# A graph network on one core: the sheaf layer's node tables from one combined product, worked bank by bank, with part of the first edge block's gathers moved into the same stage

## What was changed

The weights of the table stage are loaded during the last convolution stage, W1 and W2 in transposed order, element by element. In the table stage the three weight matrices are multiplied with each other first, while the nodes are turned, so that one product per chunk gives the whole table row. Turning, product, eviction and layout go by PSUM bank of four chunks, and ScalarE shares the evictions. GpSimd scatters a bank's four chunks when that bank's rows are laid out; the tables are stored in two parts; the heads are gathered ahead of the last two banks' scatters; and 16 of the first block's 32 source gathers follow in this stage, 8 ahead of the heads' store and 8 behind it. The buffer of these gathers and its indices live across both stages; the sheaf stage then begins with the other 16.

```diff
-            sm.load(sp, lambda: load_conv_weights(sp, io, keep["conv"][(l + 1) % 2], l + 1, weighted) if l < 3 else None)
             if l < 3:
+                sm.load(sp, lambda: load_conv_weights(sp, io, keep["conv"][(l + 1) % 2], l + 1, weighted))
                 sp.wait_ge(weighted, 16 * CONV_LOADS)
+            else:
+                sm.load(sp, lambda: load_table_weights(sp, io, keep["tab"], weighted))
+                sp.wait_ge(weighted, 16 * TAB_LOADS)
 
         @block.gpsimd
...
+TAB_LOADS = 10
+AHEAD = 2
+def table_weights(ctx, nc):
+    def sb(name, shape):
+        return ctx.enter_context(nc.sbuf_tensor(f"tab_{name}", shape, F32))
+    return {"w1": sb("w1", [F, D4]), "w2": sb("w2", [F, H16]), "mix": sb("mix", [F, 2 * H16 + F])}
+def load_table_weights(sp, io, w, weighted):
+    for d in range(D4):
+        lo = H16 * d
+        sp.dma_start(w["w1"][lo:lo + H16, :], io["L2_gnn_W1"][:, d:d + 1].rearrange("a b -> b a").to_broadcast([H16, D4]), allow_slow_non_contiguous=True).then_inc(weighted, 16)
+        sp.dma_start(w["w2"][lo:lo + H16, :], io["L2_gnn_W2"].rearrange("a b -> b a"), allow_slow_non_contiguous=True).then_inc(weighted, 16)
+    sp.dma_start(w["mix"][:, 0:H16], io["mlp1_T"][0:F, :]).then_inc(weighted, 16)
+    sp.dma_start(w["mix"][:, H16:2 * H16], io["mlp1_T"][F:2 * F, :]).then_inc(weighted, 16)
+class SheafFirst:
+    def __init__(self, ph):
+        self.got_s = ph.sb("got_s1", [P, TB, WS])
+        self.st_src = ph.sb("st_src1", [P, SB, 4], I32)
+        self.got, self.staged = ph.sem("got1"), ph.sem("staged1")
+    def stage(self, dve, keep):
+        dve.tensor_copy(self.st_src[:, :, :].rearrange("p i k -> p k i"),
+                        keep["src"][:, :].rearrange("p (k t) -> p k t", k=4)[:, :, 0:SB]).then_inc(self.staged, 1)
+    def gather(self, pool, dram, lo, hi):
+        pool.wait_ge(self.staged, 1)
+        for i in range(lo, hi):
+            for k in range(4):
+                pool.indirect_dma_start(
+                    self.got_s[:, 4 * i + k, :], None, dram["sheaf_src"],
+                    bass.IndirectOffsetOnAxis(self.st_src[:, i, k:k + 1].bitcast(U32), 0)).then_inc(self.got, 16)
 def sheaf_tables_phase(nc, io, dram, keep):
...
-            sp.wait_ge(copied, 4)
-            sp.dma_start(chunked(dram["sheaf_src"]), src_tab[:, :, :]).then_inc(stored, 16)
-            sp.dma_start(chunked(dram["table_dst"]), dst_tab[:, :, :]).then_inc(stored, 16)
-            sp.wait_ge(stored, 32)
+            lo = 4 * SPLIT
+            sp.wait_ge(tabled, SPLIT)
+            sp.dma_start(chunked(dram["table_dst"], 0, P * lo), dst_tab[:, 0:lo, :]).then_inc(stored, 16)
+            sp.dma_start(chunked(dram["sheaf_src"], 0, P * lo), src_tab[:, 0:lo, :]).then_inc(stored, 16)
+            sp.wait_ge(tabled, NG)
+            sp.dma_start(chunked(dram["table_dst"], P * lo), dst_tab[:, lo:NC, :]).then_inc(stored, 16)
+            sp.dma_start(chunked(dram["sheaf_src"], P * lo), src_tab[:, lo:NC, :]).then_inc(stored, 16)
+            sp.wait_ge(stored, 64)
...
-            pool.wait_ge(copied, 4)
-            spread_to_edges(pool, dram, keep, dst_tab, heads, stored, spread)
+            def scatter(c):
+                pool.indirect_dma_start(dram["spread"], bass.IndirectOffsetOnAxis(keep["first_idx"][:, c:c + 1].bitcast(U32), 0),
+                                        dst_tab[:, c, :], None).then_inc(spread_in, 16)
+
+            for g in range(NG):
+                if g == NG - 2:
+                    pool.wait_ge(stored, 64)
+                    pool.indirect_dma_start(heads[:, :], None, dram["table_dst"],
+                                            bass.IndirectOffsetOnAxis(keep["head_idx"][:, 0:1].bitcast(U32), 0)).then_inc(heads_in, 16)
+                pool.wait_ge(tabled, g + 1)
+                for c, _m in GROUPS[g]:
+                    scatter(c)
+            first.gather(pool, dram, 0, AHEAD)
+            pool.wait_ge(spread_in, 16 * NC)
+            pool.wait_ge(heads_in, 16)
+            pool.dma_start(dram["spread"][0:EP, :].rearrange("(q e) f -> q e f", q=4)[:, 0, :], heads[0:4, :]).then_inc(spread_in, 16)
+            first.gather(pool, dram, AHEAD, 2 * AHEAD)
+            pool.wait_ge(spread_in, 16 * (NC + 1))
...
-            for c in range(NC):
-                ins = pe.transpose(pt[0:F, P * c:P * c + P], keep["x"][:, c, :], keep["ident"][:, :])
-            ins.then_inc(turned, 1)
-            pe.wait_ge(loaded, 16 * 10)
-            pe.wait_ge(dv, 2)
-            for n, (weight, of) in enumerate(((w1x[:, :, :].rearrange("p k f -> p (k f)"), xT), (w2x[:, :], yT))):
-                pe.wait_ge(copied, n + 1)
-                for k in range(0, NP, 512):
-                    m = min(512, NP - k)
-                    ins = pe.matmul(pt[0:F, k:k + m], weight, of[:, k:k + m], start=True, stop=True)
-                ins.then_inc(mm, 1)
-            pe.wait_ge(copied, 3)
-            for c in range(NC):
-                ins = pe.matmul(pt[:, P * c:P * c + 2 * H16 + F], zT[:, P * c:P * c + P], mix[:, :], start=True, stop=True)
-            ins.then_inc(mm, 1)
+            for g in range(NG):
+                for j, (k, _m) in enumerate(GROUPS[g]):
+                    ins = pe.transpose(pt[0:F, g, P * j:P * j + P], keep["x"][:, k, :], keep["ident"][:, :])
+                ins.then_inc(turned, 1)
+                if g == 2:
+                    pe.wait_ge(built, 1)
+                    pe.matmul(pt[0:F, 7, 0:WIDE], w2x[:, :, :].rearrange("p k f -> p (k f)"), weights["mix"][:, :], start=True, stop=True).then_inc(combined, 1)
+                if g == 4:
+                    pe.wait_ge(built, 2)
+                    pe.matmul(pt[0:F, 7, P:P + WIDE], w1x[:, :, :].rearrange("p k f -> p (k f)"), both[:, :], start=True, stop=True).then_inc(combined, 1)
+            pe.wait_ge(built, 3)
+            for g in range(NG):
+                pe.wait_ge(odd if g % 2 else even, g // 2 + 1)
+                for j, (k, _m) in enumerate(GROUPS[g]):
+                    ins = pe.matmul(pt[:, g, P * j:P * j + WIDE], xT[:, P * k:P * k + P], full[:, :], start=True, stop=True)
+                ins.then_inc(made, 1)
...
+            for g in range(NG):
+                out, chunks, n = result(g)
+                act.wait_ge(made, g + 1)
+                act.activation(dst_tab[:, chunks, 0:H16], out[:, :, H16:2 * H16], ACT.Copy)
+                act.activation(src_tab[:, chunks, 0:2 * H16], out[:, :, 0:2 * H16], ACT.Copy).then_inc(halved, 1)
...
+            first.stage(dve, keep)
...
+            turned_out(1)
+            dve.wait_ge(combined, 1)
+            dve.tensor_copy(both[:, :], pt[0:F, 7, 0:WIDE]).then_inc(built, 1)
+            turned_out(3)
+            dve.wait_ge(combined, 2)
+            dve.tensor_copy(full[:, :], pt[0:F, 7, P:P + WIDE]).then_inc(built, 1)
+            turned_out(5)
             dve.wait_ge(rooted, 1)
             s.do(dve.reciprocal(keep["dis"][:, :], root[:, :]))
-            dve.wait_ge(mm, 3)
-            out = pt[:, 0:NC * P].rearrange("p (c f) -> p c f", f=P)
-            dve.tensor_copy(src_tab[:, :, 0:2 * H16], out[:, :, 0:2 * H16])
-            dve.tensor_tensor(src_tab[:, :, 2 * H16:WS], out[:, :, 2 * H16:WS], keep["dis"][:, :].rearrange("p (c o) -> p c o", o=1).to_broadcast([P, NC, F]), ALU.mult)
-            dve.tensor_copy(dst_tab[:, :, 0:H16], out[:, :, H16:2 * H16])
-            dve.tensor_copy(dst_tab[:, :, H16:2 * H16], out[:, :, 0:H16]).then_inc(copied, 1)
+            for g in range(NG):
+                out, chunks, n = result(g)
+                dve.wait_ge(halved, g + 1)
+                dve.tensor_tensor(src_tab[:, chunks, 2 * H16:WS], out[:, :, 2 * H16:WS],
+                                  keep["dis"][:, chunks].rearrange("p (c o) -> p c o", o=1).to_broadcast([P, n, F]), ALU.mult)
+                dve.tensor_copy(dst_tab[:, chunks, H16:2 * H16], out[:, :, 0:H16]).then_inc(tabled, 1)
 def sheaf_phase(nc, io, dram, keep):
...
-        got_s = [ph.sb(f"got_s{r}", [P, TB, WS]) for r in range(RING)]
-        st_src = [ph.sb(f"st_src{u}", [P, SB, 4], I32) for u in range(2)]
+        first = keep["first_block"]
+        got_s = [first.got_s if r == 1 else ph.sb(f"got_s{r}", [P, TB, WS]) for r in range(RING)]
+        st_src = [first.st_src if u == 1 else ph.sb(f"st_src{u}", [P, SB, 4], I32) for u in range(2)]
...
-                for i in range(SB):
+                for i in range(2 * AHEAD if is_block(n, 1) else 0, SB):
                     for k in range(4):
...
-            stage(0, 1)
+            dve.sem_inc(staged, 1)
...
-            sheaf_tables_phase(nc, io, dram, keep)
-            sheaf_phase(nc, io, dram, keep)
+            with phase(nc, "sg") as first_block:
+                keep["first_block"] = SheafFirst(first_block)
+                sheaf_tables_phase(nc, io, dram, keep)
+                sheaf_phase(nc, io, dram, keep)
```

(49 more changed lines are left out.)

## What the kernel has to compute

```python
xr = x.reshape(n, D, H)                          # D = 4, H = 16
xt = jnp.einsum('ndf,dk->nkf', xr, W1)
xt = jnp.einsum('ndf,fg->ndg', xt, W2)
...
xf = xt.reshape(n, D * H)
xi = xf[col]
xj = xf[row]
cat_ve = jnp.concatenate([xi, xj], axis=-1)
cat_ue = jnp.concatenate([xj, xi], axis=-1)
Fve = _householder(_mlp(cat_ve, mlp1_w, mlp1_b, mlp2_w, mlp2_b))
Fue = _householder(_mlp(cat_ue, mlp1_w, mlp1_b, mlp2_w, mlp2_b))
xjr = xj.reshape(-1, D, H)
msg = jnp.einsum('eka,ekb,ebh->eah', Fve, Fue, xjr)
msg = msg * (dis[col] * dis[row])[:, None, None]
agg = jax.ops.segment_sum(msg.reshape(-1, D * H), col, num_segments=n)
```

## The kernel as it stood

| what | value |
|---|---|
| time, median of 3 | 4136.4 us (4128.84 to 4138.24) |
| profiled execution, its own time | 4134.32 us |
| its span in the profile | 4132.5 us |
| busy share: PE, DVE, ACT, POOL | 68%, 72%, 31%, 47% |
| table stage, first to last instruction | 2632.1 to 2721.2 us of the span |
| first and last start of a sheaf gather | 2726.6 and 3737.1 us |

### One profiled run, no edit

One profiled execution on the slowest core, in us unless ns is written; L12 is line 12 of the kernel. 1 busy time (PEld: TensorE's weight loads), 2 busy tenths in 40 slices (PEclk: granted clock), 3 DMA queues, 4 the chain that ended last, 5 costly groups with the idle time before them and its releaser, 6 DMA issues. The chain is left out here.

```text
span 4132.5 us, 61567 instructions
## 1 busy us (share of the span) xinstructions
PE 2815.5 (68%) x19315; PEld 2045.5 (49%) x19315; DVE 2993.9 (72%) x5272; ACT 1274.8 (31%) x2116; POOL 1959.6 (47%) x2041
## 2 busy tenths in 40 slices
PE   1365555655534777899999999716676667776397
PEld 1243333433312444566666666415566656666265
DVE  8477777787524799867677677436878777787897
ACT  0111111111111576645455455201111111111386
POOL 6677777777750144200100011077777777771300
PEclk9867777787655799999999999756778878787698
DMA  5367766676622688544344244054656565662253
GB/s 203 85 157 175 175 171 171 159 174 169 156 57 97 252 323 307 207 173 152 113 156 155 109 156 155 1 92 79 120 110 120 113 118 110 120 120 56 92 202 117
DMA packets 735930, 596.91 MB, mean 144 GB/s; under 512 B 484833, under 2 KB 675102, under 8 KB 712278
## 3 DMA queue, kind: packets, MB, share of 16 engines
q1 hardware_dynamic: 462404, 389.89, 33.4%
q0 software_dynamic: 62080, 138.85, 12.2%
q10 hardware_dynamic: 211282, 66.03, 6.6%
HBM read 393.96 MB, written 200.61 MB: 144 GB/s over the span
## 5 line engine op out<-in xcount | busy, mean ns | idle before, releaser
L523 POOL DMA_INDIRECT ms_got_s<-table_src,ms_st_src x782 | 798.1, 1021 | 249.0 <-issue 238.2
L1822 POOL DMA_INDIRECT sh_got_s<-sheaf_src,sh_st_src x782 | 773.5, 989 | 243.3 <-issue 237.7
L1043 PE MATMUL c_pa<-c_esT,c_v 128*64 128x128 f32 (+1 forms) x5000 | 400.9, 287 | 79.1 <-DVE c_esT L1114 61.6
L1100 DVE CUSTOM_DVE_ANT_0 c_xs<-c_pa,c_logs 128x1024 f32<-128x1024 f32 (+1 forms) x400 | 379.7, 967 | 85.1 <-PE c_pa L1312 46.0
L2004 PE MATMUL sh_pin<-ident,sh_term 128*128 128x128 f32 x3200 | 414.7, 297 | 26.3 <-DVEq L1920 26.3
L2004 PEld LDWEIGHTS sh_pin<-ident,sh_term 128*128 128x128 f32 x3200 | 412.1, 214 | 28.3 <-DVEq L1920 28.3
L1233 POOL TENSOR_SCALAR c_variance<-c_moments 128x1 f32<-128x1 f32 x100 | 76.5, 765 | 684.3 <-DVE c_moments L1467 684.1
L1043 PEld LDWEIGHTS c_pa<-c_esT,c_v 128*64 128x64 f32 (+1 forms) x5000 | 277.8, 138 | 219.1 <-issue 119.2
L1025 PE MATMUL c_pa<-ident,c_xs 128*128 128x128 f32 x2500 | 375.6, 290 | 3.7 <-DVE c_res L1421 2.9
L1309 PE MATMUL c_pa<-c_kT,c_q_st 64*128 64x512 f32 (+1 forms) x800 | 342.9, 544 | 31.4 <-DVE c_peaks L1100 30.3
L653 PE MATMUL ms_pc<-ms_hot_l,ms_hot_x 128*125 128x256 bf16 (+1 forms) x1408 | 208.1, 309 | 199.0 <-DVE ms_hot_l L557 198.5
(11 more groups left out here) (377 smaller groups left out, 5114.9 us busy)
## 6 DMA issues: line engine op xcount, KB each, us to landing
c_logs<-logs SPq DMA_DIRECT2D x75, 1562.5 KB, 6.4
prefix<-ms_sums SPq DMA_DIRECT2D x44, 1792.0 KB
logs<-c_logs SPq DMA_DIRECT2D x25, 1562.5 KB, 9.7
at_logs<-logs SPq DMA_DIRECT2D x25, 1562.5 KB
runs<-ms_out_t ACTq DMA_DIRECT2D x200, 128.0 KB
sh_cont<-cont SPq DMA_DIRECT2D x100, 256.0 KB
sums<-sh_out_t ACTq DMA_DIRECT2D x100, 256.0 KB
ms_seq<-in_dst_seq SPq DMA_DIRECT2D x200, 64.1 KB
```

Of the source, the lines that this page charges most:

```text
L523: pool.indirect_dma_start(got_s[u][:, i, q, :], None, dram["table_src"], bass.IndirectOffsetOnAxis(st_src[u][:, i, q:q + 1].bitcast(U32), ...
L1043: ins = pe.matmul(self.pa[lo:lo + F, 7, 0:P], self.v[0:m, k, :], self.esT[0:m, k, :], start=(k < 2), stop=(k >= NC - 2), tile_position=(0, ...
L1100: dve.tensor_tensor_reduce(xs[:, lo:lo + m], scores(b, lo, m), logs[:, lo:lo + m], 1.0, -3e38, ALU.add, ALU.max, self.peaks[:, b:b + 1]).t ...
L1822: pool.indirect_dma_start(got_s[r][:, 4 * i + k, :], None, dram["sheaf_src"], bass.IndirectOffsetOnAxis(st_src[u][:, i, k:k + 1].bitcast(U ...
```

## On the chip

New time over old: 0.9895, so faster.

| | before | changed | ratio, 95% interval |
|---|---|---|---|
| median | 4132.6 us | 4087.05 us (4082.02 to 4093.13) | 0.9895 [0.9879, 0.9911] |
| profiled execution, span | 4132.5 us | 4091.2 us | |

The median before is now of four executions (4136.4 us was that of the first three). The kernel is 45.6 us faster; 47 were forecast. GpSimd's sheaf gathers now stand under four names, by ring buffer and index tile; the groups by line answer to the earlier trace rows.

A forecast was written before the change was run, and what follows sets the result against it. The prediction took GpSimd's gathers to bound the sheaf stage. Its terms, 44 us from the first scatter plus 4 from hidden landings minus 1.5 for a barrier, about 47 us, gave 4089 us, between 4076 and 4105.

The forecast's parts named there:

- GpSimd bounds the sheaf stage, read from 5.6 us of idle time put down to another engine: Sheaf stage: GpSimd issues 782 gathers at 1.30 us each; starting its chain earlier ends the stage earlier by the same amount.
- The first scatter 44 us earlier: Table stage: first scatter at 2642 instead of 2686.2 us, after 5.3 us turning, 1.8 us product, about 2.5 us evictions and hand-overs.
- The moved gathers cost GpSimd the same in either stage, and only hidden landings gain, 4 us: Between table and sheaf stages: 16 moved gathers stay 1.30 us each; hiding the heads' and their store's landing gains 4 us.
- One more barrier, 1.5 us back: The gathers' semaphores end in a barrier of their own, which gives back about 1.5 us.
- VectorE could take some of it back, but the margin holds: Sheaf stage: VectorE lays out the third block's indices 56 us after the start; GpSimd asks at 62 us, a thin margin.
- The slower side: 1,280 small pieces of weights delay the last convolution stage by 61 us: Element-wise W1 and W2 loads pile up on one DMA engine: about 4151 us; chance of a slower kernel 0.04.

## Looking back

### Why the prediction was right

The main cause of the 45.6 us (ratio 0.9895 [0.9879, 0.9911]; 53.8 us, 0.9879 [0.9864, 0.9894], when the kernel was run again beside the old one) is that GpSimd's first scatter starts 46 us earlier. GpSimd issues the scatters and then the 782 sheaf gathers with almost no wait, so whatever starts that chain earlier ends the sheaf stage earlier. With the old table stage put back (three full products and evictions, and its own loads of the weights) and the new order of heads and gathers kept, the first scatter fell back to 54.0 us behind the turning of the nodes and the kernel took 4134.7 us against 4134.8 before: nothing was left of the gain in the time.

That the total came within 1.4 us of the 47 forecast is in part luck. The mechanism held, but the terms missed by one to two microseconds each, in both directions, the 2.3 us that went again behind the last gather were not in the sum, and the same kernel gained 53.8 us in its second set of executions.

*GpSimd bounds the sheaf stage, read from 5.6 us of idle time put down to another engine.* Right. With 10.2 us of gathers added to GpSimd alone, ahead of the stage, the last sheaf gather came 9.7 us later, counted from the first turning in each trace (12.3 against a second trace of the changed kernel). An engine with slack would have caught that up over 1,000 us. In the times these 10 us don't show clear of the noise (4093.0 us); the reading rests on the trace.

*The first scatter 44 us earlier.* It was 46.1: 54.0 us behind the turning before, 7.9 after. The terms came out so: 5.4 us of turning with the combined weights beside it (5.3 forecast), 1.2 us to the first bank's eviction (1.8 forecast), 1.3 us of evictions and hand-overs (2.5 estimated). One of the two short terms has a cause that was not foreseen: the same 50 matmuls of the last product took 6.3 us instead of 11.0, at a granted clock of 0.91 instead of 0.50. In a second trace of the changed kernel the clock rose later, the turning took 6.0 us, and the first scatter started 8.5 us behind its beginning.

*How much of it is the order by bank.* The prediction did not split it. With the scatters held until all seven banks were laid out the first scatter started 4.6 us later (13.1 against 8.5 us behind the turning); the kernel took 4091.3 us against 4083.2 on the same chip, with intervals that overlap. So of the 46 us at the first scatter about 41 come from the products and full evictions that are gone, and 5 from starting behind the first bank. In the 41 are ScalarE's share of the evictions and the earlier loads of the weights, which no run separates; in the trace before, VectorE waited for these loads until 2638.3, 0.8 us past the end of the turning, so they are about 1 us of it; the scatters' own 32 us are on GpSimd in either order and are not saved.

*The moved gathers cost GpSimd the same in either stage, and only hidden landings gain, 4 us.* Right in kind. Up to the 17th gather the trace shows 3 us more gain than at the first scatter. With the 16 gathers moved back the kernel took 4086.4 us, ratio 0.9881 [0.9865, 0.9898], and its last gather came 3.7 us later behind the turning (6.3 against the second trace of the changed kernel); the time can't resolve that. That the move of 16 gathers, 20 us of GpSimd's work, is worth no 20 us is shown by this run.

*One more barrier, 1.5 us back.* From VectorE's last scan to the first gather of the next stage it was 13.2 us before and 13.6 after: 0.4 us, an over-estimate. In the first trace the tail from the last gather to that scan was also 2.3 us longer (76.3 and 78.6 us), in the second trace of the changed kernel not at all (76.3).

*VectorE could take some of it back, but the margin holds.* Right. VectorE laid out the third block's indices 56 us after the sheaf stage's first gather, as forecast, and GpSimd asked for them 66 us after it; the forecast had 62, from a mean of 1.30 us a gather, and the 48 gathers there took 1.37. With all 32 gathers of the first block moved ahead the margin was gone: VectorE's part of GpSimd's idle time ahead of the gathers grew from 6.0 to 20.3 us, and the kernel took 4101.2 us, ratio 0.9911 [0.9891, 0.9932]. All 32 ahead are worse than 16, because the barrier then holds VectorE's first block back: the third block's indices were laid out 142 us behind the first turning instead of 123, while GpSimd had its second block done no later.

*The slower side: 1,280 small pieces of weights delay the last convolution stage by 61 us.* It did not happen. SyncE's queue had 1,184 packets more, and the stage took 291.5 us instead of 292.4 up to the first turning.

What stays open is how much the new order of heads and gathers is worth by itself: with the old products kept it was nothing in the time and 6.8 us in the trace; with only the gathers moved back the trace showed 3.7 to 6.3 us. The first turning, ahead of which little is changed, begins anywhere from 2629.8 to 2639.0 us in the traces, and the intervals of the ratios are 4 to 9 us wide to either side, so no time here resolves less.

### What to carry to other kernels

Find the engine whose queue never waits, and price a change by the moment at which that engine's chain begins; work moved within its queue is worth only the waits that it hides. Two linear maps with nothing between them are one map, and multiplying small weights first can take whole passes of product and eviction off the path. Before more work is moved ahead of a barrier, ask what the other engines begin behind it: here 16 gathers brought no new wait, and 32 brought 14 us of it by the trace.

### What the runs showed of the hardware

TensorE's clock differed in the same product. The windows of the turning, of the standstill behind it and of the three products show it before, then those of the turning and of the one product after; columns are the window, its length, the busy time and count of PE, PEld, DVE, ACT and POOL, the granted clock as a share of full speed, and DMA.

```profile
2632.10:2638.60 6.50, 5.31 (x25) 4.26 (x25) 0.60 (x5) 1.51 (x2) 0.00 (x0) 0.61 0.03 2
2638.60:2642.10 3.50, 0.00 (x0) 0.00 (x0) 3.45 (x1) 0.00 (x0) 0.00 (x0) 0.78 0.00 0
2642.10:2653.10 11.00, 10.89 (x14) 2.95 (x14) 0.00 (x0) 0.00 (x0) 0.00 (x0) 0.50 0.00 0
2656.60:2667.60 11.00, 10.92 (x14) 3.01 (x14) 0.01 (x1) 0.00 (x0) 0.00 (x0) 0.50 0.00 0
2671.10:2682.20 11.10, 10.98 (x50) 10.74 (x50) 0.23 (x2) 0.00 (x0) 0.00 (x0) 0.50 0.00 0
```

```profile
2636.60:2642.10 5.50, 5.40 (x29) 3.89 (x29) 2.90 (x10) 3.17 (x5) 0.00 (x0) 0.65 0.00 0
2642.10:2648.50 6.40, 6.30 (x51) 6.06 (x50) 3.74 (x13) 2.68 (x14) 3.05 (x3) 0.91 0.13 22
```

Before, the clock rose from 0.50 (1.2 GHz) to 1.00 (2.4 GHz) about 5 us into the turning, near its end, and was back at 0.50 at 2641 while TensorE stood still for VectorE's eviction. Each of the three products then kept TensorE busy for 11 us, and all three ran at 0.50 throughout. After, the clock rose 3.7 us into the turning, the product followed with no pause of a microsecond, and it ran at 1.00 until 2647, then at 0.50 to its end, 0.91 on average. So in these traces the high clock came with the turning, and the new product was fast because it stood right behind it; during none of the old products did it rise. The Trainium skill, "TensorE: Matmul & The Clock Gate", section "Part 1: The HAM clock gate", says that "the default state is throttled, and activity releases the throttle"; the turning agrees with that, the three old products, 11 us of activity each at 0.50, do not. The gain is 0.6 us here on the path to the first scatter, an estimate (1.2 us for the first bank, where the old rate gives 4/25 of 11.0, 1.8). No run separates the clock from the rest of the change.

A gather on GpSimd, 0.94 us for most, took up to 2.9 us beside some VectorE work. Timeline of the changed kernel early in the sheaf stage:

```profile
2711.94 1.38 DVE L1937 COPY sh_got_s<-src_tab 128x2400 f32<-128x2400 f32 x1
2712.14 2.91 POOL L1906 DMA_INDIRECT sg_got_s<-sheaf_src,sg_st_src  x1 [0.30 <-issue]
2713.26 0.97 DVE L1938 TENSOR_TENSOR sh_zin<-src_tab,dst_tab 128x800 f32<-128x800 f32 x1
...
2727.81 1.22 DVE L1967 TENSOR_TENSOR sh_prod<-sh_basis 128x1024 f32<-128x1024 f32 x1
2727.94 1.91 POOL L1906 DMA_INDIRECT sh_got_s<-sheaf_src,sh_st_src  x1 [0.31 <-issue]
...
2742.33 8.88 DVE L1999 TENSOR_TENSOR sh_term<-sh_got_s,sh_pin 128x2048 f32<-128x2048 f32 x4
2743.62 0.94 POOL L1906 DMA_INDIRECT sh_got_s<-sheaf_src,sh_st_src  x1 [0.30 <-issue]
```

The first gather begins beside VectorE's copy and ends 0.8 us after the sum of two tiles that follows it. The Trainium skill, "SBUF — State Buffer", section "SBUF: two separate sides", says that a DMA issued by GpSimd can't get its descriptors written while VectorE runs such a copy. The trace agrees for the copy. The sum seems to have held the gather too, as the other lines suggest: the second gather begins beside a product whose inputs both lie in SBUF, with no copy near, takes 1.91 us and again ends 0.8 us after that product, while the third, beside a product that takes one input from PSUM, takes 0.94. Over the sheaf stage of this trace, every one of some 100 gathers of more than 1.1 us runs beside a VectorE operation with both inputs in SBUF, and some 190 that begin beside the product with a PSUM input took 0.94 or 0.95. No run changed VectorE's operations to test it.
